# The product of the Gaussians with W1 in four 64x64 tiles, issued behind the spreads

### Which function is being tuned?

```python
def ssp(x):
    return jax.nn.softplus(x) - LN2
offsets = jnp.linspace(0.0, CUTOFF, NG, dtype=jnp.float32)   # NG = 64
diff = e[:, :, :, None] - offsets
g = jnp.exp(coeff * diff * diff)
h = ssp(jnp.einsum('bijg,fg->bijf', g, W1) + b1)             # e is adj, NF = 128
Wf = jnp.einsum('bijf,gf->bijg', h, W2) + b2
rf = jnp.einsum('bjd,fd->bjf', r, Wa)
Wf = Wf * Am
y = jnp.einsum('bjf,bijf->bif', rf, Wf * Am)
```

### What was edited?

The waits for the Gaussians (`g_ok`) and for the free `ps_v` buffer (`h_ok`) stay in front of the step. The product itself moves behind `spread` and `rf_spread`. Instead of two matmuls, each with 64 rows of W1 and all 128 of its columns, it is four, each with 64 rows and 64 columns; the two that read the same Gaussians write the lower and the upper 64 partitions of the same 512 columns of `ps_v`. Each of the four counts `v_mm` up, so ScalarE's waits count by fours.

```diff
             def _(pe):
-                def first(k, u):
+                def may_run(k):
                     pe.wait_ge(g_ok, k + 1)
                     if is_later(k, 2):
                         pe.wait_ge(h_ok, k - 1)
+
+                def first(k, u):
                     for side in range(2):
                         half_p = slice(side * NG, (side + 1) * NG)
-                        last = nc.tensor.matmul(ps_v[:, u, side * 512:(side + 1) * 512], w1[half_p, :], gauss[half_p, u, :],
-                                                start=True, stop=True)
-                    last.then_inc(v_mm, 1)
+                        for out in range(2):
+                            half_f = slice(out * NG, (out + 1) * NG)
+                            nc.tensor.matmul(ps_v[half_f, u, side * 512:(side + 1) * 512], w1[half_p, half_f], gauss[half_p, u, :],
+                                             start=True, stop=True).then_inc(v_mm, 1)
...
                 def step(b, s, live):
                     if live(FIRST):
-                        first(back(b, s, FIRST)[2], (s - FIRST) % 2)
+                        may_run(back(b, s, FIRST)[2])
                     if live(0):
                         spread(*back(b, s, 0))
                     if live(RF):
                         c, r, k = back(b, s, RF)
                         rf_spread(r, k)
+                    if live(FIRST):
+                        first(back(b, s, FIRST)[2], (s - FIRST) % 2)
                     if live(OUT):
                         outer(*back(b, s, OUT))
...
-                        act.wait_ge(v_mm, j + 1)
+                        act.wait_ge(v_mm, 4 * j + 4)
...
-                            act.wait_ge(v_mm, k - 1)
+                            act.wait_ge(v_mm, 4 * k - 4)
```

### What did one profiled run look like?

How to read it: one execution, slowest core, us unless ns; L and a number is a source line. 1 busy time by engine, 2 the same in 40 slices (tenths; PEclk the granted TensorE clock), 3 DMA queues, 4 the chain that set the end, 5 groups by cost and what they waited for, 6 DMA issues and landing times. The chain is left out here.

```text
span 4478.3 us, 92241 instructions
## 1 busy us (share of the span) xinstructions
PE 4161.4 (93%) x27042; PEld 2904.3 (65%) x27042; DVE 3743.2 (84%) x4932; ACT 3057.1 (68%) x4202; POOL 2937.5 (66%) x2245
## 2 busy tenths in 40 slices
PE   7877776699999999999999999999999999999994
PEld 6777764466666666666666666666666666666662
DVE  5345558699999999999999999999999999999986
ACT  3333334477777777777777777777777777777771
POOL 2268884566666666666666666666666666666660
PEclk9965558799999999999999999999999999999996
DMA  3011110444444444444444444444444444444441
GB/s 89 0 28 41 42 40 7 131 161 160 160 161 159 164 161 161 160 159 161 160 161 160 163 161 160 160 159 161 161 161 159 164 161 161 160 160 160 161 141 38
DMA packets 287428, 601.86 MB, mean 134 GB/s; under 512 B 112928, under 2 KB 151968, under 8 KB 287264
## 3 DMA queue, kind: packets, MB, share of 16 engines
q1 hardware_dynamic: 286800, 599.88, 39.6%
q10 hardware_dynamic: 592, 1.58, 0.1%
HBM read 569.91 MB, written 31.46 MB: 134 GB/s over the span
## 5 line engine op out<-in xcount | busy, mean ns | idle before, releaser
L1036 POOL TENSOR_TENSOR big<-big,adj_t 128x1024 f32<-128x1024 f32 x1024 | 2426.2, 2369 | 1079.5 <-DVE big L1082 1079.4
L1008 PE MATMUL l_ps_y<-big,adj_t 128*128 128x128 f32 x16384 | 2102.1, 282 | 0.0
L1008 PEld LDWEIGHTS l_ps_y<-big,adj_t 128*128 128x128 f32 x16384 | 1907.3, 192 | 231.8 <-issue 231.8
L1047 ACT ACTIVATE big<-l_ps_v,col 128x1024 f32<-128x1024 f32 x1024 | 1141.8, 1115 | 459.9 <-PE l_ps_v L979 459.9
L1077 DVE SCALAR_TENSOR_TENSOR big<-l_ps_v,b_ln,big 128x1024 f32<-128x1024 f32 x1024 | 1314.2, 1283 | 26.5 <-ACT big L1056 1.1
L1056 ACT ACTIVATE big<-big 128x1024 f32<-128x1024 f32 x1024 | 1084.1, 1059 | 305.5 <-DVE big L1082 305.5
L1089 DVE TENSOR_TENSOR adj_t<-l_ps_rf,wt 128x1024 f32<-128x1024 f32 x1024 | 1247.0, 1218 | 0.0
L979 PE MATMUL l_ps_v<-big,w 64*128 64x512 f32 x4096 | 1160.0, 643 | 4.2 <-ACT big L1053 4.2
L1082 DVE TENSOR_SCALAR big<-big 128x1024 f32<-128x1024 f32 x1024 | 710.2, 694 | 254.4 <-ACT big L1047 248.4
L1053 ACT ACTIVATE big<-l_ps_e 128x512 f32<-128x512 f32 x1024 | 604.6, 590 | 5.6 <-PE l_ps_e L988 5.6
L988 PEld LDWEIGHTS l_ps_e<-big,half 18*128 18x128 bf16 x1024 | 92.5, 90 | 790.0 <-issue 778.6
(11 more groups left out here) (146 smaller groups left out, 2748.9 us busy)
## 6 DMA issues: line engine op xcount, KB each, us to landing
adj_t<-a_rows_dram SPq DMA_DIRECT2D x1024, 512.0 KB, 3.6
e_parts_dram<-gru_cut SPq DMA_DIRECT2D x64, 256.0 KB, 2.6
big<-e_parts_dram SPq DMA_DIRECT2D x1024, 16.0 KB
adj_parts_dram<-l3p_cut SPq DMA_DIRECT2D x96, 64.0 KB, 1.6
big<-adj_parts_dram SPq DMA_DIRECT2D x256, 24.0 KB
a_rows_dram<-big SPq DMA_DIRECT2D x32, 128.0 KB, 1.8
out_dram<-x_all SPq DMA_DIRECT2D x16, 256.0 KB, 2.3
wt<-in_weights_dram ACTq DMA_DIRECT2D x1, 1088.0 KB, 5.1
```

Source lines behind the costliest of these rows:

```text
L1008: last = nc.tensor.matmul(ps_y[:, 0:P], ws[:, u, c], ha[:, u, c], start=s == 0 and j == 0, stop=s == GPB - 1 and j == ROWS - 1)
L1036: nc.gpsimd.tensor_tensor(ha[:, u, :], h[:, u, :], a2[:, u, :], ALU.mult).then_inc(ha_ok, 1)
L1047: nc.scalar.activation(ex[:, u, :], ps_v[:, u, :], ACT.Exp, bias=col[:, C_B1:C_B1 + 1]).then_inc(ev_ok, 1)
```

### What were the times without the change?

| | before |
|---|---|
| time, median of 3 | 4483.44 us (4483.22 to 4484.71) |
| profiled execution, its own time | 4480.06 us |
| its span | 4478.3 us |
| PE, busy share of the span | 4161.4 us, 93% |
| DVE | 3743.2 us, 84% |
| ACT | 3057.1 us, 68% |
| POOL | 2937.5 us, 66% |
| groups of the stage (instructions of L1089, of L1047) | 1024 |

### What was predicted before the run?

The prediction took a one-group loop through TensorE's product, the exponential, VectorE and the rf spread as the bound: 4.70 us replaces 3.37, 1.33 us x 1024 = 1362 us, 4483 + 1362 = 5845 us, range 5690 to 6420.

### What happened to the run time?

Run time went up by 28.0%.

| | before | after |
|---|---|---|
| time, median | 4484.07 us (4483.22 to 4489.89) | 5738.36 us (5736.93 to 5741.81) |
| ratio | 1 | 1.2802, 95% interval 1.2786 to 1.2819 |
| span of the profiled execution | 4478.3 us | 5735.2 us |
| busy PE / DVE / ACT / POOL | 93 / 84 / 68 / 66% | 79 / 65 / 53 / 51% |

The account below looks back on a forecast made before the run.

Parts of the forecast that it names:

- TensorE has no gap in this stage before: Last large stage, 1024 groups of 3.37 us: W1 product 1.06, spreads 0.32, outer products 1.99 us fill TensorE.
- TensorE's work stays about what it is: W1 product on TensorE: four 64x64 tiles stream the same columns as two side-by-side 64-row products, at best in the same time.
- The new order closes the ring: Last large stage: product, exponential, cap, multiplication, spread, product takes one group instead of two; 1.33 us more per group.
- The ring's turn is up to 4.75 us, taken as 4.70: Last large stage, per group: 4.15 us to the multiplication's end, at most 0.28 to the rf spread, 0.32 to the product.
- the one from the end of the multiplication to the start of the rf spread: VectorE's multiplication ending at 2505.46 to TensorE's rf spread starting at 2505.74: at most 0.28 us.
- quicker starts as a way to 5680 us: If starts after waits are quicker than read from the rows, the kernel would take 5680 us.
- Each link begins within 0.06 us of the last one's end: W1 product's start to the multiplication's end, 4.15 us: each link begins within 0.06 us of the previous end.
- The fast clock stays: TensorE busy 3.37 of 4.70 us, 72%, keeps the fast clock; if it fell, 6400 to 6900 us.
- The strongest way to the other side: If the multiplication does not gate the spread, TensorE alone sets 3.27 us per group, 4381 us; chance of faster 0.03.
- The four tiles might run as two pairs: W1 product's tiles on TensorE as two pairs: about 1 us more per group, 6400 to 6900 us.

### Why was the prediction right, and which term was too large?

The main cause of the slowdown: the W1 product, once it is issued behind the rf spread, waits in TensorE's queue for VectorE's multiplication by W2. That multiplication stands behind the cap, and the cap waits for the exponential of the W1 product of the step before. A ring that took two groups takes one. Its turn is 4.58 us, against 3.37 us of TensorE work for a group before. Putting the product ahead of the rf spread again, with the tiles and the place behind the other spread (the one of the Gaussians' exponents) kept, brought the time from 5738.4 to 4748.6 us.

Point by point:

- *TensorE has no gap in this stage before, 1.06 + 0.32 + 1.99 = 3.37 us a group.* Right but for one step of sixteen. TensorE was busy 1492.95 of 1500 us of the stage, and halving the cap in the kernel before, on VectorE, left the time at a ratio of 1.0001 (0.9991 to 1.001). In the step in which VectorE also empties `ps_y`, the rf spread already waited for the multiplication, 0.26 us.
- *TensorE's work stays about what it is: four tiles take the same time as the two products.* For the product, right within 0.06 us. The four tiles showed 1.09 us busy against 1.13 and held the queue for 1.02 us against 1.06, but the exponential started 1.24 us after the product's start, against 1.18. With the two wide matmuls in the new order the kernel took 5683.5 us, so the tiles with their four counts of the semaphore cost some 55 of the 1254 us. The forecast left out that the two spreads run together only as neighbours: with the rf spread held back, TensorE's busy time for a group grew from 3.37 to 3.70 us. It fell into the gap and cost nothing here. The Trainium skill ("TensorEngine Tiling (Array Packing)", Theoretical Speedup) gives up to 2x for a small dimension of at most 64. This trace agrees in this sense: only W1's 64 rows are small, and the kernel before had both halves of the rows side by side already (four passes of 0.64 us within 1.13 us); its 128 columns, cut in two, make more tiles but hardly less time, 1.09 us against 1.13.
- *The new order closes the ring product, exponential, cap, multiplication, rf spread, product over one group.* Right. Adding only the rf spread's wait in front of the product, nothing moved, took the kernel before from 4480.8 to 5577.8 us. Halving the cap in the kernel after took off 247 us, where the same cut took nothing off before.
- *The ring's turn is up to 4.75 us, taken as 4.70.* This term was too large. It was 4.58 us in the trace: 0.12 us x 1024 = 123 us, and the forecast of 5845 us was 107 above the measured 5738. The link that was mis-sized is the one from the end of the multiplication to the start of the rf spread, put at up to 0.28 us. That distance was read in the kernel before, in a step where the spread was standing behind the product in TensorE's own queue (it started exactly 1.06 us after it, the product's hold), so it held queueing and not only the start after a wait. Where the spread truly waited, in the kernel after, it started 0.06 us behind the multiplication: 0.22 us less. The later result of the tiles gave 0.06 back: 4.75 - 0.22 + 0.06 = 4.59, within 0.01 of the turn. The forecast took off only 0.05, and named quicker starts as a way to 5680 us. The trace of the kernel before has the right size too, in the one step of sixteen in which the spread did wait: the multiplication ends at 2515.20 + 1.21 = 2516.41, the spread starts at 2516.47.

```profile
2515.20 1.21 DVE L1089 TENSOR_TENSOR adj_t<-l_ps_rf,wt 128x1024 f32<-128x1024 f32 x1
...
2516.47 0.39 PE L996 MATMUL l_ps_rf<-big,ones_bf 3*128 3x512 bf16 x2 [0.26 <-DVE adj_t L1089]
```

- *Each link begins within 0.06 us of the last one's end.* Not the multiplication: it starts 0.08 us ahead of the cap's recorded end (2503.63 + 0.69 = 2504.32 against 2504.24). The sum goes from start to start there, so it does not change.
- *The fast clock stays.* Right: the mean granted clock of the stretch from 2500 to 5600 us was 0.99, with TensorE busy 81% of it (2510.86 of 3100 us). The forecast had counted 72%; it is more because the exponents' spread, which before ran together with the rf spread, now stands by itself behind the outer products. The forecast rested on one stretch of 40 us, busy to 71% at a granted clock of 1.00 (2.4 GHz). The same trace has one busy to 76% at 0.50 (1.2 GHz; the first row below), so the share alone did not settle the clock, and there was luck in this step.
- *The strongest way to the other side, that the multiplication doesn't gate the spread.* It did: TensorE was idle for 888.3 us ahead of the rf spreads, 888.1 of it ended by the multiplication.
- *The four tiles might run as two pairs, at 1 us more a group.* They did not; all eight passes lie within 1.09 us.

The stretches that clock and busy time are read from (busy PE, PEld, DVE, ACT, POOL, then PEclk, DMA share, GB/s), the first two of the kernel before, the last of the kernel after:

```profile
280.00:320.00 40.00, 30.48 (x129) 28.03 (x128) 21.27 (x77) 12.97 (x64) 35.72 (x97) 0.50 0.15 40
1000.00:2500.00 1500.00, 1492.95 (x10136) 997.58 (x10136) 1371.89 (x1349) 1173.08 (x1322) 1044.89 (x441) 1.00 0.46 161
...
2500.00:5600.00 3100.00, 2510.86 (x18065) 1532.22 (x18065) 2086.79 (x2051) 1778.76 (x2008) 1582.91 (x670) 0.99 0.35 118
```

### What carries over to other kernels?

Where engines pass groups along and each takes its instructions in order, moving an instruction behind another makes it inherit that one's waits. Before such a move, follow each wait back through the queues (what stands ahead of the instruction that releases it, and what releases that) until it returns to the moved instruction, and count how many groups the ring spans: its length divided by that number is a floor on the time of a group, compared with the busiest engine's work (here 4.58 us over one group after; before, about 6.6 us over two, 3.3 a group, just under TensorE's 3.37). For the time from a release to a start, take a row whose instruction really waited on that release, not one that stood in its own engine's queue.

### What was not expected of the hardware?

- The start after a wait on the same VectorE instruction was not the same for all matmuls: the bf16 rf spread started 0.06 us behind its end, the fp32 W1 product, with three waits in front of it, 0.24 us. The fp32 type alone does not explain it, as another fp32 matmul, of full 128 rows and with two waits, started after 0.06 us. The cause of the difference stays open.
- Four 64x64 fp32 tiles released TensorE's queue 0.04 us sooner than two 64x128 ones (1.02 against 1.06 us) and yet handed their result on 0.06 us later (1.24 against 1.18 us from start to the exponential's start). Where TensorE is the limit, the first counts; in a ring, the second. The four tiles also raise the semaphore four times and the two matmuls once, and the exponential starts 0.15 us behind the recorded end of the tiles against 0.05. Whether the tiles or the counts make the difference is not shown: no run had four tiles and one count.
- Two spreads on different rows of the array, issued one behind the other, together hold TensorE for 0.32 us; with the product between them each holds it for about as long, 0.31 and 0.32 us. Moving one of them apart cost 0.27 us a group net of the tiles' gain; that kernel took 268 us more than the kernel before beside it (4748.6 against 4480.8).
